# One opening stage instead of two in a graph network's kernel

### Which function is being tuned?

```python
edge_index = jnp.stack([src, dst])
h = jnp.maximum(_layernorm(x, axis=-1), 0.0)
# layer 0: per edge an MLP of [h[src], h[dst]], 128 -> 128 -> 128 -> 64, softplus, summed into src
x = x + _L0_gnn_ref(h, edge_index, W0, b0, W1, b1, W2, b2)
h = jnp.maximum(_layernorm(x, axis=-1), 0.0)
# layer 1: z = h + segment_sum(h[src], dst); relu(z @ W1 + b1) @ W2 + b2; batch norm over nodes; h + relu(z)
x = x + _L1_gnn_ref(h, W1, b1, W2, b2, gamma, beta, src, dst)
```

### What was edited?

The stage "setup" is gone. Its weight loads are issued from ScalarE's queue in the survey, its constants are made at the survey's start, and the bound check's operations stand at three places between the survey's. SyncE's queue begins with the edge lists; each is loaded in two parts, of 112 and 13 rows, and the fields are stored in the same two parts. The value behind the last edge is written by a memset in place of a small DMA. Two survey tiles (`high`, `row`) now share storage with others. The four index tables that "prepare" made (three on GpSimd, one on VectorE) are written by GpSimd in the survey.

```diff
-        with ExitStack() as ph, nc.Block("setup") as block:
...
+                high, row = none, rank
...
+                EVEN_P = P_ // 16 * 16
+                halves = ((0, EVEN_P), (EVEN_P, P_))
+                last_rows = P_ // 32 * 32
                 with nc.Block("survey") as block:
...
+                        def bound_of_norm():
+                            dve.wait_ge(s_w, 16 * 20)
+                            V.tensor_tensor(w0_own[:, :], w0_parts[0][:, :], w0_parts[1][:, :], ALU.add)
+                            V.tensor_scalar(w0_up[:, :], w0_s[:, :], 0.0, None, ALU.max).then_inc(s_up, 1)
+                            V.tensor_scalar(w1_up[:, :], w1_s[:, :], 0.0, None, ALU.max)
+                            dve.wait_ge(s_up, 1)
+                            V.tensor_tensor(w0_up2[:, :], w0_up[:, :], w0_up[:, :], ALU.mult).then_inc(s_up, 1)
+
+                        def bound_of_first():
+                            dve.wait_ge(s_root, 2)
...
+                        def bound_of_second():
+                            dve.wait_ge(s_upper_ps, 2)
...
+                        V.memset(next_s[last_rows:P_, COLS - 1:COLS], N).then_inc(s_end, 1)
+                        V.memset(gw1_s[:, :], 0.0).then_inc(s_gz, 1)
+                        V.memset(gw2_s[:, :], 0.0).then_inc(s_gz, 1)
                         V.memset(none[:, :], 0.0)
                         V.memset(pad[:, :], -1.0)
                         V.memset(starts[:, BLOCKS:BLOCKS + 1], float(E + 2 * (ROWS - N)))
-                        dve.wait_ge(s_edges, 16 * 2)
+                        dve.wait_ge(s_ci, 1)
+                        V.tensor_scalar(twice[:, :], ident[:, :], 2.0, None, ALU.mult)
...
+                        dve.wait_ge(s_edges, 16 * 4)
                         V.tensor_copy(src_f[:, :], src_s[:, :])
...
                         link(V.tensor_tensor(start_step[:, :], next_start[:, :], first_start[:, :], ALU.subtract))
+                        bound_of_norm()
...
                         floor_of(sub_of[:, :], local[:, :], P)
+                        bound_of_first()
...
                         V.tensor_scalar(fields[:, :, 4], local[:, :], 1.0, None, ALU.add)
+                        bound_of_second()
...
                     @block.gpsimd
                     def _(pool):
-                        nc.gpsimd.iota(end_of_all[:, :], [[0, 1]], base=N, channel_multiplier=0).then_inc(s_end, 1)
+                        nc.gpsimd.memset(ident[:, :], 0.0).then_inc(s_cz, 1)
...
                         nc.gpsimd.iota(edge[:, :], [[1, COLS]], base=0, channel_multiplier=COLS,
                                        allow_small_or_imprecise_dtypes=True).then_inc(s_const, 1)
                         nc.gpsimd.affine_select(out=later[:, :], in_=ones[:, :], compare_op=ALU.is_gt, fill=0.0,
                                                 base=0, pattern=[[1, 128]], channel_multiplier=-1).then_inc(s_later, 1)
+                        nc.gpsimd.iota(groups(iota_wide[:, :], EVEN), [[1, P], [0, EVEN]], base=0, channel_multiplier=0,
+                                       allow_small_or_imprecise_dtypes=True).then_inc(s_tables, 1)
+                        nc.gpsimd.iota(iota_tile[:, :], [[1, TILES_ALL]], base=0, channel_multiplier=0,
+                                       allow_small_or_imprecise_dtypes=True).then_inc(s_tables, 1)
+                        nc.gpsimd.iota(tile_base[:, :], [[NB, BLOCKS], [0, CT]], base=0, channel_multiplier=0,
+                                       allow_small_or_imprecise_dtypes=True).then_inc(s_tables, 1)
+                        nc.gpsimd.iota(tile_sub[:, :], [[0, BLOCKS], [P, CT]], base=-P, channel_multiplier=0,
+                                       allow_small_or_imprecise_dtypes=True).then_inc(s_tables, 1)
...
+                    @block.scalar
+                    def _(act):
+                        act.preload_act_table_set(EXP_LN_SET)
...
+                        for to, fr in loads:
+                            act.dma_start(to, fr).then_inc(s_w, 16)
+                        act.wait_ge(s_gz, 2)
...
                     @block.sync
                     def _(sp):
-                        sp.dma_start(src_s[:, :], src.rearrange("(p j) -> p j", p=P_)).then_inc(s_edges, 16)
-                        sp.dma_start(dst_s[:, :], dst.rearrange("(p j) -> p j", p=P_)).then_inc(s_edges, 16)
-                        sp.dma_start(next_s[0:P_ - 1, :], dst[1:1 + (P_ - 1) * COLS].rearrange("(p j) -> p j", j=COLS))\
-                          .then_inc(s_next, 16)
+                        for to, values in ((src_s, src), (dst_s, dst)):
+                            for a, z in halves:
+                                sp.dma_start(to[a:z, :], values[a * COLS:z * COLS].rearrange("(p j) -> p j", j=COLS))\
+                                  .then_inc(s_edges, 16)
+                        sp.wait_ge(s_end, 1)
+                        for a, z in ((0, EVEN_P), (EVEN_P, P_ - 1)):
+                            sp.dma_start(next_s[a:z, :], dst[1 + a * COLS:1 + z * COLS].rearrange("(p j) -> p j", j=COLS))\
+                              .then_inc(s_next, 16)
                         sp.dma_start(next_s[P_ - 1:P_, 0:COLS - 1],
                                      dst[1 + (P_ - 1) * COLS:E].rearrange("(p j) -> p j", p=1)).then_inc(s_next, 16)
-                        sp.wait_ge(s_end, 1)
-                        sp.dma_start(next_s[P_ - 1:P_, COLS - 1:COLS], end_of_all[:, :]).then_inc(s_next, 16)
                         sp.wait_ge(s_chain, at_step[PLACED])
-                        sp.dma_start(edge_fields[0:E, :].rearrange("(p j) k -> p (j k)", p=P_),
-                                     fields[:, :, :].rearrange("p j k -> p (j k)")).then_inc(s_out, 16)
+                        for a, z in halves:
+                            sp.dma_start(edge_fields[a * COLS:z * COLS, :].rearrange("(p j) k -> p (j k)", j=COLS),
+                                         fields[a:z, :, :].rearrange("p j k -> p (j k)")).then_inc(s_out, 16)
...
         def prepare(h0_cols):
-                        G.iota(iota_tile[:, :], [[1, TILES_ALL]], base=0, channel_multiplier=0,
...
-                        pool.wait_ge(const_made, 3)
...
-                        V.tensor_copy(groups(iota_wide[:, :], EVEN), iota_h[:, :].unsqueeze(2).to_broadcast([128, P, EVEN]))\
-                         .then_inc(wide_made, 1)
-                        dve.wait_ge(wide_made, 3)
-                        dve.wait_ge(const_made, 3)
+                        dve.wait_ge(wide_made, 2)
...
-        survey()
...
-            prepare(h0_cols)
+            with ExitStack() as tables:
+                EVEN = RAW + RAW % 2
+                iota_wide = tables.enter_context(nc.sbuf_tensor("iota_wide", [128, P * EVEN], F16))
...
+                survey()
+                prepare(h0_cols)
```

More of the change, by code:

```diff
@@ L176, in gnn_program @@
         s_cz, s_ci, s_w, s_pm = sem("const_zeroed"), sem("const_made"), sem("weights_loaded"), sem("pair_mean_made")
-        s_gz = sem("diagonal_zeroed")
+        s_gz, s_tables = sem("diagonal_zeroed"), sem("tables_made")
         s_wd = sem("diagonal_loaded")
@@ L304, in survey @@
                 (src_f, dst_f, next_f, own, own_upto, own_before, edge, rank, blk_of, next_blk, seam, tile_of, sub_of,
-                 local, place, far, work, none, high, row) = (whole(n) for n in (
+                 local, place, far, work, none) = (whole(n) for n in (
                      "src_f", "dst_f", "next_f", "own", "own_upto", "own_before", "edge", "rank", "blk_of", "next_blk",
-                     "seam", "tile_of", "sub_of", "local", "place", "far", "work", "none", "high", "row"))
+                     "seam", "tile_of", "sub_of", "local", "place", "far", "work", "none"))
+                high, row = none, rank
                 fields = ph.enter_context(nc.sbuf_tensor("survey_fields", [P_, COLS, FIELDS], F16))
@@ L310, in survey @@
                 later = small("later", 128, 128)
-                end_of_all = ph.enter_context(nc.sbuf_tensor("survey_end_of_all", [1, 1], I32))
+                w0_parts = [small(f"w0_part{k}", HID, 128) for k in range(2)]
+                w0_up, w0_up2, w1_up = (small(n, HID, 128) for n in ("w0_up", "w0_up2", "w1_up"))
+                norm_log, norm, upper, below = (small(n, w, HID) for n, w in (
+                    ("norm_log", 1), ("norm", 1), ("upper", 3), ("below", 2)))
                 offset, total, seam_at, seam_blk, first_start, next_start, start_step = (
@@ L344, in floor_of @@
                             link(V.tensor_copy(to, as_int[:, :]))
+                        def bound_of_norm():
[7 more added lines that the diff above has]
+                            dve.wait_ge(s_root, 2)
+                            V.scalar_tensor_tensor(upper[:, 0:1], norm[:, :], 1.01, b0_s[:, :], ALU.mult, ALU.add)\
+                             .then_inc(s_up, 1)
+                            dve.wait_ge(s_up, 3)
```

(118 more changed lines are left out.)

### Where does the old version spend its time?

One profiled execution on the slowest core, in us unless ns is written; L12 is line 12 of the kernel. 1 busy time (PEld: TensorE's weight loads), 2 busy tenths in 40 slices (PEclk: granted clock), 3 DMA queues, 4 the chain that ended last, 5 costly groups with the idle time before them and its releaser, 6 DMA issues. The chain is left out here.

```text
span 1837.8 us, 36712 instructions
## 1 busy us (share of the span) xinstructions
PE 1444.8 (79%) x10165; PEld 1084.7 (59%) x10165; DVE 1019.1 (55%) x3262; ACT 949.5 (52%) x2310; POOL 996.3 (54%) x1004
## 2 busy tenths in 40 slices
PE   0066649999999999999999999467676766766756
PEld 0055537777777777777777777344444444444434
DVE  4899954555555555555555555444444444444344
ACT  0099957777777676767676767212122121111244
POOL 0288845444544454444444444277777777777500
PEclk9999999999999999999999999788788788788765
DMA  1277743545454545444454544322222232222179
GB/s 36 60 161 167 167 116 86 140 109 139 111 137 116 132 114 135 124 124 127 122 129 119 134 115 120 79 62 62 62 64 64 58 66 61 62 61 61 24 241 319
DMA packets 435963, 201.57 MB, mean 110 GB/s; under 512 B 382585, under 2 KB 408710, under 8 KB 435866
## 3 DMA queue, kind: packets, MB, share of 16 engines
q1 hardware_dynamic: 343384, 142.00, 29.8%
q0 software_dynamic: 28224, 32.57, 8.6%
q10 hardware_dynamic: 64258, 25.65, 5.1%
HBM read 131.49 MB, written 55.79 MB: 102 GB/s over the span
## 5 line engine op out<-in xcount | busy, mean ns | idle before, releaser
L836 POOL DMA_INDIRECT fast_gathered<-h_table,fast_gather_i x441 | 423.5, 960 | 475.8 <-PE bank L978 295.7
L1190 POOL DMA_INDIRECT fast_gathered<-h_neighbours_table,far_src x441 | 420.6, 954 | 168.9 <-issue 134.1
L1095 ACT ACTIVATE fast_h<-bank,b_s 128x384 f32<-128x384 f32 (+1 forms) x490 | 299.6, 622 | 179.0 <-PE bank L1005 141.5
L1250 PE MATMUL node_sums<-twice,fast_self_rows 128*64 128x128 f32 x784 | 127.5, 396 | 196.4 <-DMA fast_gathered<-h_neighbours_table,far_src 183.9
L1102 ACT ACTIVATE fast_h<-fast_h 128x384 f32<-128x384 f32 (+1 forms) x490 | 263.8, 558 | 0.0
L1250 PEld LDWEIGHTS node_sums<-twice,fast_self_rows 128*64 128x64 f32 x784 | 109.2, 204 | 234.5 <-issue 219.6
L1281 ACT ACTIVATE fast_z_in<-node_sums 128x512 f32<-128x512 f32 x49 | 29.3, 597 | 421.4 <-PE node_sums L1256 421.4
L1014 PE MATMUL bank<-fast_h,w_s 128*128 128x384 f32 (+1 forms) x490 | 236.2, 564 | 2.8 <-ACT fast_h L1102 1.9
L1256 PE MATMUL node_sums<-fast_hot,fast_gathered 128*64 128x256 f32 (+1 forms) x980 | 212.5, 440 | 0.0
L1049 PE MATMUL node_sums<-fast_message,fast_hot 128*128 128x80 f32 x1568 | 200.9, 276 | 0.0
L1235 DVE BATCH_NORM_STATS2 z_stats<-z_t (+1 forms) x48 | 33.3, 694 | 292.0 <-ACT z_t L1292 292.0
(11 more groups left out here) (236 smaller groups left out, 2579.5 us busy)
## 6 DMA issues: line engine op xcount, KB each, us to landing
fast_local<-local_rows SPq DMA_DIRECT2D x49, 576.0 KB, 5.5
h_neighbours_table<-fast_h_rows SPq DMA_DIRECT2D x49, 320.0 KB, 6.1
fast_self_rows<-h_neighbours_table SPq DMA_DIRECT2D x49, 320.0 KB, 3.1
h_table<-prep_normed ACTq DMA_DIRECT2D x49, 256.0 KB, 2.7
fast_own_rows<-h_table SPq DMA_DIRECT2D x49, 256.0 KB
fast_own_cols<-h_cols SPq DMA_DIRECT2D x49, 256.0 KB
x_plus_h<-fast_total SPq DMA_DIRECT2D x49, 256.0 KB, 6.4
finish_resid<-x_plus_h SPq DMA_DIRECT2D x49, 256.0 KB, 4.4
```

Source lines behind the costliest of these rows:

```text
L836: pool.indirect_dma_start(gathered[slot][:, j * D:(j + 1) * D], None, h0_t, bass.IndirectOffsetOnAxis(ap=gather_i[q][:, n:n + 1], axis=0))\
L1095: A(to[at][:, 0:w], psum[:, 0:w], ACT.Exp, bias=b_s[:, :]).then_inc(done, 1)
L1190: pool.indirect_dma_start(gathered[q][:, c * MW:(c + 1) * MW], None, h1_t, bass.IndirectOffsetOnAxis(ap=far_src[:, tile:tile + 1], axis=0))\
L1250: nc.tensor.matmul(banks[6 + q % 2][h * D:(h + 1) * D, k * P:(k + 1) * P], self_rows[q][:, at:at + D], twice[:, :], start=(k == 0), stop=F ...
```

### How long did it take before?

| what | value |
|---|---|
| median time of 3 runs | 1837.85 us (1837.67 to 1840.36) |
| the profiled execution: time, span | 1840.06 us, 1837.8 us |
| 0 to 18 us (setup): VectorE busy, GpSimd busy | 3.21 us, 3.39 us |
| the bound check's VectorE operations in setup, without waits | 14.02 to 14.79, 16.00 to 16.34, 17.02 to 17.81 us |
| 18 to 77 us (survey): VectorE busy, DMA share | 43.01 us, 0.10 |
| 250 to 1090 us: TensorE busy, granted clock | 823.95 us, 1.00 |
| 1090 to 1820 us: TensorE busy, granted clock | 504.45 us, 0.79 |

### What was expected?

Until 77 us one dependence chain (setup, edge lists, VectorE's survey, fields written, norm tables) was taken to bound the kernel; 22.7 - 2 - 1 + 1.2 + 1.9 = 22.8 us saved gave 1815 us, range 1810 to 1821.

### Did it help?

Faster: a run takes 1.0% less time than it did.

| | median | runs |
|---|---|---|
| before | 1838.97 us | 1837.67 to 1840.36, 4 runs |
| changed | 1819.43 us | 1817.48 to 1822.63, 4 runs |

The ratio is 0.9896 (95% interval 0.9882 to 0.991): 19.5 us less. The profiled execution of the changed kernel took 1820.15 us, its span is 1816.3 us.

A forecast was written before the change was run, and what follows sets the result against it.

The forecast's parts named there:

- lists sooner, conversions undisturbed: Kernel's start: with edge lists issued at 0.8 us, the last conversion starts near 8 us instead of 30.72, 22.7 us gone.
- GpSimd's tables slow VectorE: Survey's start: GpSimd's table writing overlaps the first survey steps and may slow a few of them, 1 us lost.
- bound check in VectorE's chain: Survey: the bound check's eleven small operations are added to VectorE's chain, about 2 us lost.
- store off the survey's end: Survey's end: the fields' store in two parts takes about 4 us, so VectorE's end binds, 1.2 us gone.
- tables out of the next stage: Next stage's start: the first sum goes when x lands, no longer waiting for GpSimd's tables until 81.53, 1.9 us gone.
- all lists are there by 8 us: Kernel's start: edge lists issued at 0.8 us behind nothing all land by about 8 us, with the weight loads beside them.
- the split takes the lists and the store to all engines: List transfers: 125 rows use about five of 16 engines, 112 can use all; about 4 us of transfer instead of 11.
- The way to a slower kernel: Edge stage: granted clock of 0.79 reaches into it; 100 us of it cost 27 us, ending at 1842 us; slower 0.02.

### Why the prediction held within its range, and which terms it missed

The main cause of the gain: the edge lists no longer wait behind the weights. Issued at 0.79 us instead of 18.08, they let the survey's first comparison start at 12.72 us instead of 31.33. With the lists put back behind the weights, and nothing else, the kernel took 1832.98 us (0.9959 of before, where the changed kernel is at 0.9896), and the first norm sum (VectorE's first operation on `x` in the stage "prepare") came at 73.23 us instead of 61.61: 11.6 of the 19.9 us by which the change brought that sum forward.

The forecast was 1815 us in a range of 1810 to 1821; measured were 1819.43. That is inside by 1.6 us, and one of the four launches (1822.63) lay outside, so the range held with some luck. Of the 4.4 us between the two, 2.9 are the sum's errors; 1.1 come from before's median, 1838.97 beside the changed kernel and 1837.85 when the forecast was made. The sum of 22.8 us is compared here with the trace, term by term, up to the first norm sum (81.53 before, 61.61 after):

| term | forecast | measured | from |
|---|---|---|---|
| lists sooner, conversions undisturbed | 22.7 | 21.7 | first comparison 31.33 before, 9.62 with the tables written later |
| GpSimd's tables slow VectorE | -1 | -3.1 | 9.62 without, 12.72 with them |
| bound check in VectorE's chain | -2 | -1.6 | comparison to last operation, 43.37 before, 45.00 after |
| store off the survey's end | 1.2 | 1.4 | VectorE's end to next stage, 2.13 and 0.71 |
| tables out of the next stage | 1.9 | 1.5 | stage start to first sum, 4.54 and 3.02 |
| sum | 22.8 | 19.9 | |

- The step that failed is the cost put on GpSimd's table writing, that it "may slow a few of them: 1 us", meaning the survey's first operations. It was 3.1 us: the conversions are not slowed a little, they wait. The three list conversions took 3.44, 0.92 and 1.64 us instead of 0.58 each, and each ended about 0.44 us after a table did. With the tables written later they took 0.58 us again and the comparison started at 9.62. With the weight loads held back instead, and the DMA queues quiet from 6.8 to 8.8 us, the first conversion still took 3.76 us and ended with the table: DMA traffic is not the cause. The Trainium skill, page "SBUF — State Buffer", section "Who interferes with whom", says that copies, casts and tensor_scalar in their two-port modes and a GpSimd instruction shut each other out for the whole instruction, and that a tensor_tensor suffers only from a GpSimd instruction that reads. The traces agree: a conversion waits for a table's end (3.44 against 0.58 us), while tensor_tensor keeps its 0.99 us beside `tile_sub` and `iota_wide`, which only write.
- That all lists are there by 8 us came nearly true. With the tables written later the third conversion waited for its list until 9.01, so 22.7 us became 21.7.
- That the split takes the lists and the store to all engines was right. With lists and fields moved whole again the kernel took 1824.95 us: the comparison started at 16.23 instead of 12.72, and the queue waited 9.1 us for the fields instead of 3.6. Together that is 4.8 us at the first norm sum. The Trainium skill, page "DMA: Bandwidth & Descriptors", section "Why a DMA increments its semaphore by 16 and not by 1", says that a DMA uses the largest number of engines up to 16 that divides the slowest dimension of both its sides. That is 5 for 125 rows, and 16 for 112. The traces agree: two to three tenths of the engines busy before (four in one slice, where the forecast read three at most), and up to nine tenths in the run with the weight loads held back, where the split lists move alone. The store kept up to nine tenths busy in two parts, and two to four tenths when moved whole.
- Moving the tables out of the next stage saved 1.5 us there, as forecast in kind (1.9). But in the place where the change writes them they cost more than that. With the tables put back alone the first norm sum came at 60.15 us, 1.46 us sooner than in the changed kernel; with the tables written later in the survey it came at 59.39. In one trace of each the lead holds up to the batch norm's aggregate near the end (1731.4 and 1729.9, against 1732.6), but the launches, 0.9901 and 0.9894 of before against 0.9896, do not show it.
- The way to a slower kernel, a granted TensorE clock of 0.79 reaching into the edge stage, did not happen. From 260 to 1120 us the granted clock is 1.00 (the 2.4 GHz level) in both traces, with TensorE busy for 851.72 us before and 859.13 after.

Undone one at a time, the order (11.6), the split (4.8) and the tables (-1.5) do not add up to 19.9, since they overlap: behind the weights, the conversions no longer meet the tables. With the lists put back behind the weights, the one-stage kernel is still 8.3 us ahead of before at the first norm sum (73.23 against 81.53). Its trace shows where: 5.6 us between the first list's issue and the first comparison (7.68 against 13.25), 1.3 by issuing that list at 16.74 instead of 18.08, 1.4 at the survey's end and 1.6 at the next stage's start, less 1.6 for the bound check in VectorE's chain.

Not separated: how much of the 5.6 us is the split's and how much that of the small DMA that became a memset. Differences of 2 us between runs can't be told from the times, since launches of one kernel differ by more.

### What carries over to other kernels?

Look first at what the longest dependence chain of a start-up waits for, and issue that load first: here that was worth 11.6 us, and the arithmetic of the chain itself was not touched. "The other engine is idle there" is not enough for moving work to GpSimd: look at which VectorE operations run beside it, and put it beside those with two large operands that keep their time, not beside casts or tensor_scalar on the critical path (here they lost 3.1 us). When a transfer keeps only a few DMA engines busy because of its row count, try a part with a multiple of 16 rows and a rest, for the store as much as for the load: 112 and 13 rows in place of 125 were worth 4.8 us here.

### What did the runs show of the hardware that was not expected?

An `iota` of GpSimd (it writes a counting pattern) is dear in some shapes: the 128x2304 table with each value 18 times took 4.29 us, both beside VectorE's casts and beside its tensor_tensor, where VectorE's copy of the same table took 1.64 us beside GpSimd's other tables. A 128x1024 `iota` took 0.98 us, and `tile_base` of only 441 elements, in a pattern of 49 by 9, 1.52 us where nothing held it up.

The wait hits small operations just as hard: `seam_hot`, 49 elements wide and 0.31 us by itself, took 1.27 us beside `tile_base`.

GpSimd loses time as well. `tile_base`, 1.52 us where nothing held it up, took 1.72 us beside the list conversions, and 2.51 us in the kernel before, beside VectorE's copy of the wide table. So the tables at the start of the next stage were already in each other's way before the change.
